# Adding the skip term in PSUM where the sum over states is turned back to channels, with u read back from DRAM

**Trace summary.** The page is one execution under the profiler, slowest core; times in us unless marked ns, Lnnn a source line. Parts: engine busy times, 40 slices in busy tenths (PEclk is TensorE's granted clock), DMA queues, the critical chain, the costliest instruction groups (busy, mean ns, idle before and its releaser), DMA issues. The chain is left out here.

```text
span 7897.7 us, 101470 instructions
## 1 busy us (share of the span) xinstructions
PE 7065.0 (89%) x31116; PEld 4066.9 (51%) x31116; DVE 7088.7 (90%) x6228; ACT 6092.9 (77%) x13283; POOL 6673.4 (84%) x3115
## 2 busy tenths in 40 slices
PE   7899998989899889998998999999998989987799
PEld 3455555555555555555555555555555555554564
DVE  5999999999999999999999999999999999999755
ACT  7788888888888888777777777777777877776564
POOL 5899999999999999998999999999999999999010
PEclk9899999999999999999999999999999999998899
DMA  2111121111111111221111111111111111111665
GB/s 88 59 65 64 60 65 51 59 63 65 64 65 60 63 50 59 63 68 64 59 54 53 46 53 54 55 54 49 54 54 45 53 54 54 55 45 48 229 236 186
DMA packets 236621, 549.97 MB, mean 70 GB/s; under 512 B 32752, under 2 KB 33008, under 8 KB 216496
## 3 DMA queue, kind: packets, MB, share of 16 engines
q1 hardware_dynamic: 206384, 492.07, 19.0%
q10 hardware_dynamic: 29696, 51.40, 1.8%
HBM read 441.66 MB, written 101.71 MB: 69 GB/s over the span
## 5 line engine op out<-in xcount | busy, mean ns | idle before, releaser
L1138 POOL TENSOR_TENSOR bu<-w,b_rep 128x1022 f32<-128x1022 f32 x2048 | 4801.8, 2363 | 601.4 <-DVE h L1255 590.0
L1255 DVE TENSOR_TENSOR_SCAN h<-decay,bu 128x1024 f32<-128x1024 f32 x2048 | 4632.8, 2278 | 278.9 <-ACT decay L888 184.8
L620 PEld LDWEIGHTS turn<-ident_m,h 128*128 128x128 f32 x16384 | 1996.4, 144 | 2844.9 <-issue 1402.6
L888 ACT ACTIVATE decay<-delta,neg_a 128x511 f32<-128x511 f32 x4096 | 2666.0, 685 | 688.4 <-DVE h L1255 687.1
L620 PE MATMUL turn<-ident_m,h 128*128 128x128 f32 x16384 | 2569.7, 281 | 608.4 <-DVE acc L1277 550.0
L1277 DVE SCALAR_TENSOR_TENSOR acc<-turn,c_now,acc 128x512 f32<-128x512 f32 x3072 | 2166.8, 736 | 263.9 <-PE turn L620 207.4
L1180 POOL TENSOR_TENSOR prod<-prod 128x1024 f32<-128x1024 f32 x448 | 1059.9, 2366 | 11.9 <-ACT prod L918 11.9
L542 PE MATMUL proj<-x_conv,w_in 128*128 128x512 f32 x2048 | 1056.7, 611 | 1.2 <-ACT x_conv L878 0.9
L918 ACT ACTIVATE prod<-turn,c_now 128x512 f32<-128x512 f32 x1024 | 701.3, 685 | 449.3 <-PE turn L620 438.9
L542 PE MATMUL proj<-x_gate,w_in 128*128 128x512 f32 x2048 | 1021.0, 596 | 0.0
L542 PE MATMUL proj<-conv_in,conv_diag 128*128 128x512 f32 x1984 | 1017.2, 610 | 0.9 <-ACT halo L777 0.9
(11 more groups left out here) (167 smaller groups left out, 5784.9 us busy)
## 6 DMA issues: line engine op xcount, KB each, us to landing
b_rep<-b_rows SPq DMA_DIRECT2D x1024, 256.0 KB, 3.2
x_gate<-xt SPq DMA_DIRECT2D x32, 1024.0 KB, 7.0
xt<-stage ACTq DMA_DIRECT2D x128, 256.0 KB, 2.4
x_conv<-xt SPq DMA_DIRECT2D x31, 1024.0 KB, 6.9
x_gate<-in_x_dram SPq DMA_DIRECT2D x16, 1024.0 KB, 5.3
x_l<-in_x_dram SPq DMA_DIRECT2D x16, 1024.0 KB, 10.0
m_l<-xt SPq DMA_DIRECT2D x16, 1024.0 KB, 8.6
x<-x_l SPq DMA_DIRECT2D x16, 1024.0 KB, 7.4
```

The costliest lines, as they stand in the source:

```text
L620: mm = pe.transpose(out[:, b * P:(b + 1) * P], h[:, (G * GROUPS + k) % H_RING, b, j * P:(j + 1) * P], ident[:])
L888: act.activation(decay[:, (G * SLOTS_BODY + s) % DEC_RING, 1:T], delta[:, blk, 1:T], ACT.Exp, scale=neg_a[:, n, blk:blk + 1]).then_inc(dec ...
L1138: pool.tensor_tensor(bu[:, (G * PAIRS + s // 2) % BU_RING, :, 1:T], w[:, blk:blk + 2, 1:T], b_rep[:, g % B_RING, 1:T].unsqueeze(1).to_broa ...
L1255: dve.tensor_tensor_scan(h[:, (G * GROUPS + k) % H_RING, 2 * pr:2 * pr + 2, :].rearrange("p b t -> p (b t)"), decay[:, at:at + 2, :].rearr ...
```

**Starting point.**

- median of 3 runs: 7899.95 us
- the profiled execution's own time: 7899.44 us
- its span: 7897.7 us
- PE busy: 7065.0 us (89%)
- PEld busy: 4066.9 us (51%)
- DVE busy: 7088.7 us (90%)
- ACT busy: 6092.9 us (77%)
- POOL busy: 6673.4 us (84%)
- mean granted clock of TensorE: 0.974
- written to and read from HBM: 101.71 MB and 441.66 MB

**Reference program.**

```python
u = jax.nn.silu(xc).transpose(0, 2, 1)
x_dbl = jnp.einsum('bld,ed->ble', u, W_x)
dt, Bm, Cm = jnp.split(x_dbl, [DT_RANK, DT_RANK + D_STATE], axis=-1)
delta = jax.nn.softplus(jnp.einsum('blr,dr->bld', dt, W_dt) + b_dt)
dA = jnp.exp(jnp.einsum('bld,dn->bldn', delta, A))
dBu = jnp.einsum('bld,bln,bld->bldn', delta, Bm, u)
def step(h, inp):
    dA_t, dBu_t, C_t = inp
    h = dA_t * h + dBu_t
    return (h, jnp.einsum('bdn,bn->bd', h, C_t))
_, ys = jax.lax.scan(step, h0, (...))
y = ys.transpose(1, 0, 2) + u * Dp
y = y * jax.nn.silu(z)
return jnp.einsum('bld,od->blo', y, W_out)
```

**Change tried.** The skip tiles are gone from TensorE's list, and with them ScalarE's copy to `acc`. `turn_y` first multiplies D (a diagonal, 128x128) by the block of u (128x512) into the PSUM buffer and then turns the four pieces of `acc` into it without clearing it. The block of u is needed after the buffer `u` has been filled for the next chunk, so each half of `u` is stored to DRAM (1 MB) once its silu is done, and each block (256 KB) is loaded into one of two buffers `u_back`, on the SyncE queue, between the loads of the rows of B. ScalarE builds the diagonal for each y tile, into one of two buffers. The first addition to an `acc` tile becomes a multiplication that overwrites it. The y tiles of the second half are further apart, the silus of u are 3 and 2 slots later, those of z 2 earlier (of the second half) or at the same slot as before (of the first), and the timetable has the weights of the new tiles.

```diff
-SILU_LATER = (1, 2, 1, 3)
+SILU_LATER = (4, 4, 1, 1)
...
-Y_AT = ((116, 118, 120, 122), (22, 25, 27, 29))
-SKIP_AT = ((7, 4, 5, 8), (36, 37, 44, 45))
-LAST_SKIP = [("skip", hf, SKIP_AT[hf].index(max(SKIP_AT[hf]))) for hf in range(2)]
+Y_AT = ((116, 118, 122, 124), (20, 28, 36, 44))
+DIAG_AT = {106: (0, 0), 110: (0, 1), 119: (0, 2), 121: (0, 3), 12: (1, 0), 17: (1, 1), 26: (1, 2), 34: (1, 3)}
+U_LOAD_AT = {25: [(0, 0)], 26: [(0, 1)], 30: [(0, 2)], 31: [(0, 3)], 3: [(1, 0)], 4: [(1, 1)], 7: [(1, 2)], 9: [(1, 3)]}
+U_STORE_AT = {12: 0, 18: 1}
 TURNS = 2
...
-WEIGHT = {"x_proj": 1.1, "delta": 1.25, "delta_next": 1.25, "turn_c": 0.5, "norm": 0.5, "state": 0.55, "skip": 1.05, "y": 0.55}
+WEIGHT = {"x_proj": 1.1, "delta": 1.25, "delta_next": 1.25, "turn_c": 0.5, "norm": 0.5, "state": 0.55, "y": 1.6}
...
-            earliest = end_of["conv", NB - 1] + TAKE_LATER.get(("conv", NB - 1), 0) + TAKE_LAG + SILU_LATER[1] + 1
+            earliest = end_of["conv", NB - 1] + TAKE_LATER.get(("conv", NB - 1), 0) + TAKE_LAG + SILU_LATER[1] + 4
...
-    d_diag = sb("d_diag", [P, NB, P])
+    d_diag = sb("d_diag", [P, 2, P])
+    u_back = sb("u_back", [P, 2, T])
...
+    def y_number(X, hf, b):
+
+        return X * NB + hf * HB + b
+
+    def y_turned(G, kind, hf, b):
+
+
+        if hf == 1:
+            old = ("y", 0, b + 2) if b < 2 else ("y", 1, b - 2)
+            behind = b < 2
+        else:
+            if b < 2 and kind.first:
+                return None
+            old, behind = ("y", 1, b + 2) if b < 2 else ("y", 0, b - 2), False
+        if behind:
+            return turn_base(G, kind) - TURN_TILES + ALL_TURNS.index[old] + 1
+        return turn_base(G, kind) + kind.turns.index[old] + 1
+
...
+        def store_u(X, hf):
+
+            sp.wait_ge(u_set, X * 2 + hf + 1)
+            sp.dma_start(d["u_rows"][X, :, hf * HB:hf * HB + HB, :], u[:, hf * HB:hf * HB + HB, :]).then_inc(u_stored, 16)
+
+        def load_u(G, kind, hf, b):
+
+            X = G - hf
+            n = y_number(X, hf, b)
+            sp.wait_ge(u_stored, (X * 2 + hf + 1) * 16)
+            free = y_turned(G, kind, hf, b)
+            if free is not None:
+                sp.wait_ge(turn_full, free)
+            sp.dma_start(u_back[:, n % 2, :], d["u_rows"][X, :, hf * HB + b, :]).then_inc(uback_in[n % 2], 16)
 
...
+                if k in U_STORE_AT and kind.has("conv"):
+                    store_u(G + 1, U_STORE_AT[k])
+                for hf, b in U_LOAD_AT.get(k, []):
+                    if hf == 0 or not kind.first:
+                        load_u(G, kind, hf, b)
...
-        def skip(out, G, layer, hf, j):
-
-            pe.wait_ge(dd_set, layer + 1)
-            pe.wait_ge(u_set, G * 2 + (hf + 1))
-            for b in range(HB):
-                mm = pe.matmul(out[:, b * P:(b + 1) * P], u[:, hf * HB + b, j * P:(j + 1) * P], d_diag[:, hf * HB + b, :],
-                               start=True, stop=True)
-            mm.then_inc(turn_full, 1)
-
-        def turn_y(out, joined, hf, b):
-
+        def turn_y(out, joined, X, hf, b):
+
+            n = y_number(X, hf, b)
+            pe.wait_ge(dd_set, n + 1)
+            pe.wait_ge(uback_in[n % 2], (n // 2 + 1) * 16)
+            pe.matmul(out, d_diag[:, n % 2, :], u_back[:, n % 2, :], start=True, stop=False)
             pe.wait_ge(vsum_set, joined)
             for j in range(J):
-                mm = pe.transpose(out[:, j * P:(j + 1) * P], acc[:, hf, j, b * P:(b + 1) * P], ident[:])
+                mm = pe.matmul(out[:, j * P:(j + 1) * P], acc[:, hf, j, b * P:(b + 1) * P], ident[:], start=False, stop=j == J - 1,
+                               is_transpose=True)
             mm.then_inc(turn_full, 1)
 
         def turn_tile(G, kind, tile):
             what, x, j = tile
             out = turn_bank(G, kind, tile)
-            if what == "skip":
-                skip(out, G, kind.layer, x, j)
             if what == "state":
                 turn_states(out, G - (tile in CARRIED), x, j)
             if what == "y":
-                turn_y(out, sum_base(G, kind) + (kind.sums.index(("join", x)) + 1 + C_PROD), x, j)
+                turn_y(out, sum_base(G, kind) + (kind.sums.index(("join", x)) + 1 + C_PROD), G - x, x, j)
...
-        def set_d(G, layer):
-
-            act.wait_ge(skip_weights_in, layer * 16 + 16)
-            if layer > 0:
-                act.wait_ge(turn_full, turn_base(G - 1, Kind(layer - 1)) + ALL_TURNS.index[LAST_SKIP[1]] + 1)
-            for b in range(NB):
-                ins = act.activation(d_diag[:, b, :], ident[:], ACT.Copy, scale=par[:, PAR - 1, b:b + 1])
-            ins.then_inc(dd_set, 1)
+        def set_d(G, kind, hf, b):
+
+            X = G - hf
+            n = y_number(X, hf, b)
+            act.wait_ge(skip_weights_in, X // NC * 16 + 16)
+            free = y_turned(G, kind, hf, b)
+            if free is not None:
+                act.wait_ge(turn_full, free)
...
-        def conv(src, X, skipped, b):
+        def conv(src, X, b):
 
 
             act.wait_ge(w_set, X * NB + (b + 1))
-            if skipped is not None:
-                act.wait_ge(turn_full, skipped)
+            act.wait_ge(u_stored, ((X - 1) * 2 + b // HB + 1) * 16)
             act.activation(u[:, b, :], src, ACT.Identity, bias=par[:, conv_bias, b:b + 1]).then_inc(proj_done, 1)
...
-        def copy_skip(G, kind, tile):
-
-            _, hf, j = tile
-            act.wait_ge(turn_full, turn_base(G, kind) + (kind.turns.index[tile] + 1))
-            act.copy(acc[:, hf, j, :], turn[:, BANK[tile], :]).then_inc(v_done, 1)
...
+            first, before = False, ("state", k - 1 - by_act(("state", k - 1, j)), j)
             if before[1] < hf * STATES:
 
-                dve.wait_ge(v_done, act_base(G, kind) + (kind.turns.by_act["skip", hf, j] + 1 + C_PROD))
+                first = True
+                old = "y", hf, HB - 1
+                if hf == 1 and not kind.first:
+                    dve.wait_ge(turn_full, turn_base(G, kind) + (kind.turns.index[old] + 1))
+                if hf == 0 and not kind.first:
+                    dve.wait_ge(turn_full, turn_base(G, kind) + (ALL_TURNS.index[old] + 1 - TURN_TILES))
             elif tile in CARRIED and before not in CARRIED:
                 dve.wait_ge(x_done, dve_base(G, kind) + (ALL_TURNS.by_dve[before] + 1 + C_TURN - ALL_TURNS.n_dve))
             else:
                 dve.wait_ge(x_done, dve_base(G, kind) + (kind.turns.by_dve[before] + 1 + C_TURN))
-            dve.scalar_tensor_tensor(out, src, scalar, out, ALU.mult, ALU.add).then_inc(x_done, 1)
+            if first:
+                dve.tensor_scalar(out, src, scalar, None, ALU.mult).then_inc(x_done, 1)
+            else:
+                dve.scalar_tensor_tensor(out, src, scalar, out, ALU.mult, ALU.add).then_inc(x_done, 1)
 
         def gate_y(G, kind, tile):
 
```

More of the change, by code:

```diff
@@ L43 @@
          4, 0), ('conv', 3, 0), ('conv_half', 5, 0), ('conv', 4, 0), ('conv_half', 6, 0), ('conv', 5, 0),
-         ('conv_half', 7, 0), ('conv', 6, 0), ('conv', 7, 0), ('norm', 0, 0), ('out', 0, 0), ('norm', 1, 8),
-         ('x_proj', 0, 0), ('norm', 2, 0), ('norm', 3, 0), ('turn_c', 0, 0), ('out', 1, 0), ('delta_next', 0, 0),
+         ('conv_half', 7, 0), ('conv', 6, 0), ('conv', 7, 0), ('norm', 0, 0), ('out', 0, 0), ('norm', 1, 8), ('norm', 2, 0),
+         ('x_proj', 0, 0), ('norm', 3, 0), ('turn_c', 0, 0), ('out', 1, 0), ('delta_next', 0, 0),
          ('delta_next', 1, 0), ('out', 2, 0), ('delta_next', 2, 0), ('delta_next', 3, 4), ('out', 3, 0), ('gate', 0,
@@ L98, in turn_tiles @@
         for hf in range(2):
-            if s in SKIP_AT[hf]:
-                order[s].append(("skip", hf, SKIP_AT[hf].index(s)))
             if s in Y_AT[hf]:
@@ L171, in by_act @@
 def by_act(tile):
-    return tile[0] == "skip" or tile[0] == "state" and tile[2] == V_AT[tile[1] % 2]
+    return tile[0] == "state" and tile[2] == V_AT[tile[1] % 2]
 def emptied_before(q):
@@ L370, in mamba_stack @@
     dd_set = sem("dd_set")
+    u_stored = sem("u_stored")
+    uback_in = [sem(f"uback_in{r}") for r in range(2)]
     z_set = sem("z_set")
@@ L493, in body @@
                     load_delta_weights(new)
-                if k == 16 and kind.leaves:
-                    sp.wait_ge(dd_set, new)
-                    load_skip_weights(new)
+                if k == 16 and kind.enters:
+                    sp.wait_ge(dd_set, y_number(G - 1, 1, HB - 1) + 1)
+                    load_skip_weights(kind.layer)
                 if k == 25 and next_but_one < LAYERS and not kind.last:
@@ L523, in _ @@
         load_first(0)
+        for hf in range(2):
+            store_u(0, hf)
         for layer in range(LAYERS):
@@ L530, in _ @@
             body(end, Kind(layer, at_end=True))
+        for b in range(HB):
+            load_u(G_END, Kind(LAYERS - 1, over=True), 1, b)
         sp.wait_ge(out_stored, 16 + LAYERS * NC * KD * 16)
@@ L748, in clear_halo @@
             act.wait_ge(halo_set, layer + 1)
-        def set_d(G, layer):
```

(28 more changed lines are left out.)

**Forecast.** VectorE was taken to bound the Mamba part, at 225.7 us a chunk. Gains of 1.7, 2.1 and 1.0 us less 1.8 us of new waits net 3.0 us, times 32 chunks 96 us: 7804 us, range 7738 to 7875 us.

**After the run.** The kernel now needs 1.5% less time.

The kernel after takes 7781.32 us (median of 4 runs, 7779.28 to 7782.23), beside 7899.36 us for the kernel before. The ratio is 0.985, with a 95% interval of 0.9833 to 0.9868: 118 us less, or 3.7 us for each of the 32 chunks.

What follows compares the result with a forecast made beforehand.

Steps and rivals of the forecast that it cites:

- The wait of the first additions for ScalarE's copy: VectorE's first addition of a tile waits for ScalarE's copy of the last skip tile; all 1.7 us a chunk gone.
- A third of the waits for turned tiles: VectorE's waits for turned tiles, 6.4 us a chunk; a third put down to skip tiles taking buffer turns, 2.1 us gained.
- 1.8 us of new ones: Each y tile takes about 1 us longer and holds its buffer for it; 1.8 us of new waits charged.
- The y tiles' product: TensorE's product over 512 columns in each y tile, two passes in float32: 7.9 us a chunk, charged as 1.8 us of waits.
- The waits for decays: VectorE's waits for decays, 5.9 us a chunk; 1.0 us gained as ScalarE loses eight copies and silus move.
- Off the crowded slots: ScalarE's silus are moved off the crowded slots; part of the 1.0 us taken from the waits for decays.
- TensorE gains little: TensorE's skip matmuls, 8.9 us a chunk, give way to the y tiles' products, 7.9 us a chunk.
- The way to the slower side: SyncE's queue waits for y tiles, loads B late, GpSimd starves: 4.6 us new waits a chunk, 7950 us; slower, chance 0.08.

**Why the prediction was right.**

The prediction was 7804 us in a range of 7738 to 7875; the kernel after took 7781.3 us, against 7899.4 us before. Direction and size held: 3.7 us a chunk of about 225.7 us, where 3.0 were forecast. The main cause is the one named: the eight skip tiles of a chunk stood in VectorE's way. With these tiles left out and every other piece of work in its old slot, the kernel took 7680.5 us, so they cost 220 us. The change takes them away and loses about half of that gain again. With the skip term added in the y tiles, and every projection and silu in its old slot, the kernel took 7702.1 us, 196 us less than before; with the slots that the changed timetable gave them, and the silus at their old distance behind their projections, 7812.6 us. Each kernel taken against the runs of before beside it, the new slots lose 112 us, and the silus' new distance wins 34 us back. The forecast had neither the size of the gain nor this loss: that its sum came near is in part luck, as two terms that were too small cancel. Term by term:

- **The wait of the first additions for ScalarE's copy, 1.7 us a chunk, would go.** The row is gone. But the same additions still wait, for turned tiles, 99.8 us between 500 and 7000 us or 3.4 us a chunk, where they wait 0.7 us with the projections in their old slots; so not all of it can be booked as gain. The copies were worth more than this wait, though: with only the copies and the wait behind them taken out of the kernel before, it took 7794.9 us, 105 us or 3.3 us a chunk less. Beside the 1.7 us, a copy keeps a turn buffer from TensorE (waits for turned tiles 1.0 us a chunk less without it) and delays ScalarE's decays (0.4 us less).
- **A third of the waits for turned tiles, 2.1 us a chunk, would go with the skip tiles, and 1.8 us of new ones would come with the y tiles.** Here the step failed: the two nearly cancel, as forecast, but both are larger, and the second has another cause. Leaving out the skip tiles takes these waits from 6.2 to 2.3 us a chunk, 3.9 us, so the first term was too small. In the kernel after they are 7.1 us, so 4.8 us a chunk are new, where 1.8 were charged. The cause of the new ones is not the y tiles' product but where the timetable put the projections, and with them ScalarE's silus. With the skip part of the change alone (the silus at their old distance behind their projections) the kernel took 7812.6 us and had 8.6 us of such waits a chunk; with projections and silus put back in their old slots and nothing else changed, 7702.1 us and 3.1 us. The forecast did not look at the projections' slots at all. Which of them does the harm was not separated by runs. The traces show where it goes. In the kernel with the skip part alone three of a chunk's four silus, each with its two table loads, keep ScalarE from multiplying its turned tile, and TensorE waits for that tile's buffer, 2.29, 1.69 and 1.98 us in one chunk; over the run it is 6.0 us a chunk against 0.3 us with the old slots. In the kernel after that wait is small (6.8 us in all between 500 and 7000 us), but the transposes of `norm` wait 2.11 us for ScalarE, which is in the silu and the table load behind it, VectorE waits 2.54 us for the states behind them, and 2.42 us again where x_proj runs at half the clock.
- **The y tiles' product costs 1.8 us a chunk.** Its size is right with projections and silus in their old slots: 7702.1 us with the product against 7643.5 us without it, 58.6 us or 1.8 us a chunk. In the kernel after it costs nothing: without the product it took 7794.6 us, 13 us more.
- **The waits for decays would give 1.0 us a chunk.** They fell by 2.4 us, from 5.8 to 3.5. But that fall can't be booked as gain. With the silus alone set further back in the kernel before, and the projections behind them with them, they fell from 5.8 to 1.6 us a chunk and the time did not fall (7902.9 against 7896.6 us), since the waits for turned tiles rose from 6.2 to 8.9 us. Nor do the copies make them: with the skip term in the y tiles and all silus in their old slots they are 5.2 us a chunk. Together with the skip term, the silus' new distance brings 34 us. "Off the crowded slots" was not looked up in the timetable: the silus of u went from slots 39 and 65 to 40 and 64.
- **TensorE gains little.** It was busy for 7065.0 us before and 7040.2 after; the y tiles' product keeps it busy for 77.8 us in 9 chunks, 8.6 us a chunk, where 7.9 were forecast. Still, its time counts where slots are crowded: with three quarters of the skip products left out, the kernel took 7848.5 us, 52 us less.
- **The way to the slower side, SyncE's queue held up by y tiles.** The queue waited 509 us for them between 500 and 7000 us, but GpSimd waited only 1.5 us for rows of B. It has two groups' rows ahead, and that was enough.

The 3.9 us that the skip tiles' absence takes from one kind of wait is not the 6.9 us of time (220 / 32) that it brings; the first additions' wait, 1.7 us, and 0.9 us of decays make up most of the rest. The parts measured one at a time (105 us for copies with their wait, 52 us for three quarters of the products) sum to less than 220 us; the remainder can lie in the last quarter of the products, the turns in the two buffers, ScalarE's wait for the last skip tile before it writes the next u (38.6 us between 500 and 7000 us), and in that the parts work on one another. It was not split further.

**What to carry to other kernels.**

When tiles that share a short ring of buffers leave a tuned schedule, look first at what is rescheduled with them: here the same work in other slots lost 112 us of 196. Read the slots as they come out, for every engine: a lag that is counted from another piece of work moves with it. Add up the waits of the bounding engine and compare the sum, not one kind; moving the silus took 4.2 us a chunk off one row, and the time did not fall. A tile that is relayed by a second engine (product, copy, addition) costs that engine's queue and the buffer, more than the wait that carries its name: 105 us here, where that wait was 1.7 us in each of 32 chunks, 54 us.

**What the runs showed of the hardware.**

A short idle of TensorE can cost more than itself. In the kernel after TensorE was idle for 2.11 and 1.72 us around 2210 to 2217 us and had only transposes otherwise; the granted clock was 0.79 in the mean from 2210 to 2215 us and then 0.50, that is 1.2 of 2.4 GHz, until about 2223 us, and four matmul instructions over 512 columns took 3.68 us in place of 1.93. In the kernel before the granted clock at x_proj (2263 to 2275 us) was 1.00. It was 1.00 there also around an idle of 2.49 us that ended at 2218.02 us, with products shortly before and after it. The Trainium skill ("TensorE: Matmul & The Clock Gate", Part 4: PE-mode transpose) says that transposes do not count as busy for the clock in the way that matmuls do. The trace agrees in so far as the clock fell in a stretch in which TensorE did transposes alone; it had idle time there as well, and no run parts the two.

In the kernel after the `TENSOR_SCALAR` that reads only the turned tile in PSUM took 742 ns for 128x512, no less than the `SCALAR_TENSOR_TENSOR` that reads `acc` as well (738 ns), so not reading `acc` saved nothing on VectorE. And 134 MB more through the DMA queues (549.97 to 684.05 MB) left the landing time of the rows of B at 3.3 us (3.2 before).
